# First norm by halves with smaller weight pieces, first scores by pairs, left norm inside the projection, tokens laid out by partition

## The edit

- Prefix tokens are copied in two halves, and their norm goes by halves: statistics, root, transposes, high and low part, and the first output tile's products, 256 tokens at a time.
- The first layer's weights come as four pieces of 256 columns instead of two of 512, each one output tile; ScalarE makes the four high parts, VectorE the low ones. The sum behind the flag reads the low part for these. The own tokens are loaded after two weight pieces.
- The norm of the own tokens (B) is made by GpSimd, and TensorE transposes it after all four tiles of the first layer for A, where it did so after two.
- The scores of the first chunk go pair by pair, each after its own query tile; the keys' part of chunk 1 on VectorE moves between the two masks of chunk 0.
- The norm of the left tokens is transposed inside the projection, the first tile of the left half comes ahead of the projection's transposes, and part of a hidden layer stands where unread transposes stood.
- The last product goes to two banks, one for each 128 tokens, and is stored by two queues. Tokens lie in memory as the partitions hold them, on the way in and out; the host rearranges them.

```diff
-    PIECES = [(0, FH), (FH, H1), (H1, H1 + 2 * FH), (H1 + 2 * FH, H2), (H2, H2 + 2 * FH), (H2 + 2 * FH, W3), (W3, WCOLS)]
+    PIECES = [(k * FH // 2, (k + 1) * FH // 2) for k in range(4)] + [(H1, H1 + 2 * FH), (H1 + 2 * FH, H2), (H2, H2 + 2 * FH), (H2 + 2 * FH, W3), (W3, WCOLS)]
     NPC = len(PIECES)
...
             for p in ps_:
                 place(("Q", p), turn(), "phi" if clipped_by_pool(("Q", p)) else "relu", ("Q", p))
-        place_norm("A", 6)
-        place_first("A", (0, 1))
-        place_norm("B", 7)
-        place_first("A", (2, 3))
-        place_first("B")
+        for h in range(2):
+            place(("T", "A", h), 6 + h, "lo_A", h)
+        place_first("A")
+        place_norm("B", 6)
+        place_first("B", (0, 1, 2))
         place("flag", 7, "flag", "flag")
+        place_first("B", (3,))
         place_hidden("H1", "A")
         place_hidden("H1", "B", (0, 1))
...
                 place(("OT", n, j), turn(), "out_lo", (n, j))
         place(("proj", 1), turn(), "proj_rows", 1)
         place_norm("tL", 6)
+        place_first("L", (0,))
         place(("rows", 1), turn(), "y", 1)
-        place_first("L")
+        place_first("L", (1, 2, 3))
         place_norm("fR", 7)
         place_hidden("F1", "R")
...
         place_hidden("H1", "R", (3,))
         place_hidden("H2", "R")
-        place_last("W3", "R")
+        for q in (2, 3):
+            place(("W3", q), turn(), "scaled_rows", q)
         HIDDEN = ("H1", "H2", "F1")
         gates = [j for j in jobs if j[0] == "g"]
...
-        HI_BY_ACT = (1,)
+        HI_BY_ACT = (0, 1, 2, 3)
         signal("w_hi_act", HI_BY_ACT)
         signal("w_hi", [k for k in range(NPC) if k not in HI_BY_ACT])
-        LO_BY_POOL = (1,)
-        signal("w_lo_pool", LO_BY_POOL)
-        signal("w_lo", [k for k in range(NPC) if k not in LO_BY_POOL])
-        SUM_BY_DVE = (3, 5)
-        signal("sum_dve", SUM_BY_DVE)
-        signal("sum_act", [k for k in range(NPC) if k not in SUM_BY_DVE])
+        signal("w_lo", range(NPC))
+        SUM_BY = {4: "sum_dve", 7: "sum_dve"}
+        sum_by = [SUM_BY.get(k, "sum_act") for k in range(NPC)]
+        for name in ("sum_dve", "sum_act"):
+            signal(name, [k for k in range(NPC) if sum_by[k] == name])
...
-            for u, name in enumerate(("x_prefix", "x_own")):
-                sp.dma_start(x_tok[u][:, :, :], t[name].rearrange("(q p) d -> p q d", p=P)).then_inc(in_x[u], 16)
+            for h in range(2):
+                own = slice(2 * h, 2 * h + 2)
+                sp.dma_start(x_tok[0][:, own, :], t["x_prefix"].rearrange("p (q d) -> p q d", d=D)[:, own, :]).then_inc(in_first[h], 16)
             for k, (a, b) in enumerate(PIECES):
                 sp.dma_start(w_raw[:, a:b], t["ternary"][:, a:b]).then_inc(in_w[k], 16)
-                if k == 0:
+                if k == 1:
+                    sp.dma_start(x_tok[1][:, :, :], t["x_own"].rearrange("p (q d) -> p q d", d=D)).then_inc(in_own, 16)
+                if k == 2:
                     sp.dma_start(sc[:, :], t["vectors"]).then_inc(in_v, 16)
             for k in ATTN:
...
-            for U in "LR":
-                sp.wait_ge(*done("added", ("W3", U)))
-                sp.dma_start(out.rearrange("(q p) d -> p q d", p=P)[:, half_tokens(U), :], x_tok[1][:, half_tokens(U), :])\
-                    .then_inc(out_done, 16)
-            sp.wait_ge(out_done, 32)
+            sp.wait_ge(*done("added", ("W3", "L")))
+            sp.dma_start(out.rearrange("p (q d) -> p q d", d=D)[:, half_tokens("L"), :], x_tok[1][:, half_tokens("L"), :]).then_inc(out_done, 16)
+            sp.wait_ge(*done("last_added", "last_added"))
+            sp.dma_start(out.rearrange("p (q d) -> p q d", d=D)[:, 2, :], x_tok[1][:, 2, :]).then_inc(out_done, 16)
+            sp.wait_ge(out_done, 48)
...
+            def first_norm(h):
+                pe.wait_ge(*done("xn_A", h))
+                transposes(("T", "A", h), [xn[0][:, q, :] for q in (2 * h, 2 * h + 1)])
+            def first_in_halves():
+                hi, lo = norm_parts("A")
+                to = {x: use((x, "A", 0)) for x in "gv"}
+                for h in range(2):
+                    own = slice(h * HALF, (h + 1) * HALF)
+                    pe.wait_ge(*done("lo_A", h))
+                    for x, w in (("g", W1), ("v", W2)):
+                        cols = slice(w, w + P)
+                        ins = two_or_three(to[x][:, own], 3, [(cols, hi[:, own], lo[:, own], None)])
+                        if h:
+                            ins.then_inc(*finished((x, "A", 0)))
...
+            def hidden_layer(kind, U, terms, ms=range(KT), ks=range(KT)):
                 w, source = {"H1": (H1, "v"), "H2": (H2, "H1")}[kind]
                 hi, lo = ah[U][dst(source)], al[U][dst(source)]
                 ahead = [m for m in ms if m < 2] if len(ms) > 1 else []
-                order = [(m, k) for k in range(KT) for m in ahead]
+                order = [(m, k) for k in ks for m in ahead]
                 order += [(m, k) for m in ms if m not in ahead for k in range(KT)]
                 to = {}
                 for m, k in order:
                     if k == 0:
                         to[m] = use((kind, U, m), WIDTH[U])
+                    elif m not in to:
+                        to[m] = bank((kind, U, m), WIDTH[U])
...
                 hi, lo = ah[U][dst("H2")], al[U][dst("H2")]
-                job = ("W3", U)
-                b = use(job, HALF)
-                for k in range(KT):
+                rows = [use(("W3", q), P) for q in (2, 3)]
+                for k in range(KT - 1):
...
                         for q in range(2):
-                            ins = nc.tensor.matmul(b[:, q * P:(q + 1) * P], x[:, k, q * P:(q + 1) * P], w[:, cols], start=(k == 0 and j == 0 and q == 0),
-                                                   stop=(k == KT - 1 and j == terms - 1), skip_group_check=True)
-                ins.then_inc(*finished(job))
+                            nc.tensor.matmul(rows[q], x[:, k, q * P:(q + 1) * P], w[:, cols], start=(k == 0 and j == 0), stop=False)
+                k = KT - 1
+                cols = slice(W3 + k * P, W3 + (k + 1) * P)
+                pe.wait_ge(*done("gelu_hi", ("H2", U, k)))
+                for x, w in ((hi, wh), (hi, wl))[:terms - 1]:
+                    for q in range(2):
+                        nc.tensor.matmul(rows[q], x[:, k, q * P:(q + 1) * P], w[:, cols], start=False, stop=False)
+                pe.wait_ge(*done(low_by(("H2", U, k)), ("H2", U, k)))
+                for q in range(2):
+                    nc.tensor.matmul(rows[q], lo[:, k, q * P:(q + 1) * P], wh[:, cols], start=False, stop=True).then_inc(*finished(("W3", q + 2)))
...
-                pe.wait_ge(*done("phi", ("Q", PR - 1)))
+                if n == 0:
+                    to = [use(("S", n, h)) for h in range(2)]
+                    for p in range(PR):
+                        pe.wait_ge(*done("phi", ("Q", p)))
+                        for h in range(2):
+                            for m, rows in enumerate(pair_rows):
+                                ins = nc.tensor.matmul(to[h][pair_rows[1 - m], p * DH:(p + 1) * DH], kf[rows, p, h * DH:(h + 1) * DH],
+                                                       qf[rows, p, h * DH:(h + 1) * DH], start=True, stop=True)
+                            if p == PR - 1:
+                                ins.then_inc(*finished(("S", n, h)))
+                    return
...
+                    if k == 2 * len(parts) // 3 - 1:
+                        between()
...
                         block_first("L")
                     outputs_t(n)
                 unread(7, ("proj", 1))
-                projection(1)
-                norm("tL")
+                projection(1, lambda: norm("tL"))
+                first("L", terms, (0,))
                 rows(1)
-                unread(2, ("g", "L", 0))
-                first("L", terms)
+                first("L", terms, (1, 2, 3))
                 unread(6, ("T", "fR"))
                 norm("fR")
-                unread(8, ("F1", "R", 0))
+                hidden_layer("H1", "L", terms, (0, 1), (0,))
+                unread(4, ("F1", "R", 0))
                 block_first("R")
-                hidden_layer("H1", "L", terms, (0, 1))
+                hidden_layer("H1", "L", terms, (0, 1), (1, 2, 3))
                 hidden_layer("H1", "L", terms, (2,))
                 block_last("R")
                 hidden_layer("H1", "L", terms, (3,))
...
                 last_by_tokens("R", terms)
             pe.wait_ge(*done("ident", "ident"))
-            unread(38, ("T", "A"))
-            norm("A")
-            unread(8, ("g", "A", 0))
+            unread(22, ("T", "A", 0))
+            first_norm(0)
+            unread(3, ("g", "A", 0))
+            first_norm(1)
+            unread(3, ("g", "A", 0))
             weights_ready((0,), 3)
-            first("A", 3, (0, 1))
+            first_in_halves()
+            weights_ready((1,), 3)
```

(199 more changed lines are left out.)

18 lines of the change are left out of this document (7 added, 11 removed).

## What the kernel has to compute

```python
x = x + 0.5 * ffn(layernorm(x))
x = x + attn(layernorm(x))
x = x + 0.5 * ffn(layernorm(x))

def ffn(x):          # hidden width 512; every weight is -1, 0 or 1, with a scale for each output
    h = silu(tlin(x, w1, s1)) * tlin(x, w2, s2)
    h = gelu(tlin(h, h1, sh1))
    h = gelu(tlin(h, h2, sh2))
    return tlin(h, w3, s3)

def attn(x):         # 16 heads of 64
    x = x + linear_attention(layernorm(x, g1, b1)) @ Wo   # phi = elu + 1, causal, running sums of K V
    return x + gelu(layernorm(x, g2, b2) @ Wf1) @ Wf2
```

## The kernel as it stood

| | |
|---|---|
| time, median of 3 runs | 176.57 us |
| the profiled execution's own time | 176.31 us |
| its span, slowest core | 174.5 us |
| TensorE (PE) busy | 164.8 us, 94% |
| VectorE (DVE) busy | 123.4 us, 71% |
| ScalarE (ACT) busy | 119.6 us, 69% |
| GpSimd (POOL) busy | 67.0 us, 38% |
| chain that ended last, by engine | PE 71%, ACT 10%, DVE 7%, issue 5%, DMA 3%, POOL 2% |
| GpSimd, 11.10 to 23.00 us / 23.00 to 54.00 us | 7.55 us / 25.91 us busy |

### Profiler output for the unedited kernel

How to read it: one execution, slowest core, us unless ns; L and a number is a source line. 1 busy time by engine, 2 the same in 40 slices (tenths; PEclk the granted TensorE clock), 3 DMA queues, 4 the chain that set the end, 5 groups by cost and what they waited for, 6 DMA issues and landing times.

```text
span 174.5 us, 4177 instructions; the slowest of 8 cores (173.4 to 174.5 us)
## 1 busy us (share of the span) xinstructions
PE 164.8 (94%) x1641; PEld 140.4 (80%) x1641; DVE 123.4 (71%) x259; ACT 119.6 (69%) x238; POOL 67.0 (38%) x68
## 2 busy tenths in 40 slices
PE   6979999999999999999978999999999998999992
PEld 6968678888777777878767988998998887988991
DVE  0899999999547959956559697685496587258312
ACT  3168769698868699595997456449973167867870
POOL 2445699999653504124300000003240136355330
PEclk9999999999999999999999999999999999999999
DMA  6899940000000000000432703501400000000001
GB/s 115 200 304 287 361 139 0 0 2 0 0 4 0 0 0 0 4 0 16 112 92 47 166 6 74 117 0 25 101 4 4 0 6 0 0 0 4 30 2 34
DMA packets 7204, 9.83 MB, mean 56 GB/s; under 512 B 912, under 2 KB 4624, under 8 KB 7184
## 3 DMA queue, kind: packets, MB, share of 16 engines
q1 hardware_dynamic: 7184, 9.55, 20.6%
HBM read 6.11 MB, written 0.26 MB: 36 GB/s over the span
## 4 chain that ended last, share of the span: by engine, by line
PE 71%; ACT 10%; DVE 7%; issue 5%; DMA 3%; POOL 2%; POOLq 0%; SPq 0%; ACTq 0%
PE banks L653 20%; PE banks L606 13%; PE banks L620 8%; PE banks L599 7%; PE banks L741 6%; PE banks L802 5%; PE banks L784 5%; PE banks L823 4%; DMA x_tok<-in_x_own 3%; PE banks L708 2%; ACT ee L1010 1%; PE banks L594 1%; ACT rr L1012 1%; ACT fullLR L996 1%; DVE nh L1204 1%
## 5 line engine op out<-in xcount | busy, mean ns | idle before, releaser
L1517 POOL TENSOR_TENSOR alB<-fullAB,ahB 128x512 fp32r<-128x512 f32 x11 | 17.1, 1569 | 6.8 <-ACT ahB L997 5.6
L1517 POOL TENSOR_TENSOR alA<-fullAB,ahA 128x512 fp32r<-128x512 f32 x10 | 17.9, 1809 | 3.5 <-DVE ahA L1271 2.1
L1010 ACT ACTIVATE ee<-banks 128x512 f32<-128x512 f32 x24 | 14.7, 620 | 6.1 <-PE banks L606 4.4
L996 ACT ACTIVATE fullAB<-banks,sc 128x512 f32<-128x512 f32 x16 | 11.0, 690 | 5.9 <-PE banks L653 5.9
L1517 POOL TENSOR_TENSOR alL<-fullLR,ahL 128x256 fp32r<-128x256 f32 x13 | 9.5, 732 | 12.9 <-ACT ahL L997 9.6
L1316 DVE SCALAR_TENSOR_TENSOR kt<-ee,rr 128x512 f32<-128x512 f32 x16 | 10.8, 688 | 4.7 <-ACT rr L1012 4.6
L606 PE MATMUL banks<-wah,nh 128*128 128x512 f32 x32 | 13.5, 421 | 0.1
L1505 POOL TENSOR_TENSOR root_fL<-spread_fL,power 128x2 f32<-128x2 f32 x1 | 0.7, 726 | 32.6 <-DVE spread_fL L1182 32.6
L741 PEld LDWEIGHTS banks<-vt,kt 64*64 64x64 f32 (+1 forms) x352 | 11.5, 135 | 1.9 <-issue 1.1
L1012 ACT ACTIVATE rr<-banks 128x512 f32<-128x512 f32 x21 | 13.0, 619 | 0.0
L653 PE MATMUL banks<-ahA,wh 128*128 128x512 f32 x32 | 12.8, 400 | 0.2 <-issue 0.2
(11 more groups left out here) (216 smaller groups left out, 502.0 us busy)
## 6 DMA issues: line engine op xcount, KB each, us to landing
vs<-vt SPq DMA_DIRECT2D x16, 130.0 KB, 2.4
w_raw<-in_ternary SPq DMA_DIRECT2D x4, 512.0 KB, 9.3
a_raw<-in_attn SPq DMA_DIRECT2D x4, 512.0 KB, 14.1
w_raw<-in_ternary SPq DMA_DIRECT2D x3, 256.0 KB, 6.2
qo<-qf SPq DMA_DIRECT2D x3, 256.0 KB, 3.1
f_raw<-in_plain SPq DMA_DIRECT2D x1, 512.0 KB, 16.1
x_tok<-in_x_prefix SPq DMA_DIRECT2D x1, 256.0 KB, 3.7
x_tok<-in_x_own SPq DMA_DIRECT2D x1, 256.0 KB, 5.1
```

What stands on the lines that cost most here:

```text
L996: nc.scalar.activation(kept_full(job), src, ACT.Gelu, **scale).then_inc(*step("gelu_full", job))
L1010: nc.scalar.activation(ee[k % NE][:, :], bank(job), ACT.Exp).then_inc(*step("exp", job))
L1517: nc.gpsimd.tensor_tensor(al[U][dst(kind)][:, m, :], kept_full(job), ah[U][dst(kind)][:, m, :].bitcast(F32), ALU.subtract).then_inc(*step( ...
```

## Forecast, written ahead of the run

The prediction took TensorE, busy for 94% of the span, to bound the kernel. Its terms summed as 0.8 (start) + 0.5 (scores) + 0.3 (left norm) + 0.1 (last output) = 1.7 us, so 174.9 us, range 173.2 to 176.3.

## Measured

The edit cost 4.2% of the run time.

The changed kernel took 184.03 us (median of four runs, 183.62 to 184.10) against 176.55 us, a ratio of 1.0417 with a 95% interval of 1.0395 to 1.0439: 7.5 us slower.

The account below looks back on a forecast made before the run.

Parts of the forecast that it names:

- The forecast gain: Whole kernel: 0.8 + 0.5 + 0.3 + 0.1 = 1.7 us saved; chance of faster 0.83.
- The first product comes near 7.8 us: Start: copying tokens by halves and loading the second set later brings the first product from 11.13 to near 7.8 us.
- The second norm is uncovered: Start: nothing covers the second norm after A's first layer, about 2.3 us of idle TensorE; about 1.1 us remains.
- GpSimd's low parts cap the gain: First stage: GpSimd makes low parts back to back and hardly starts earlier, so 0.8 us is counted.
- The strongest way to slower: First stage: uncovered norm and later GpSimd start make low parts about 1.5 us late, 177.5 us; chance of slower 0.11.
- Scores by pairs give 0.5 us: First scores: end about 1.7 us earlier, but masks wait for query copies with keys' work between them; 0.5 us counted.
- The left norm inside the projection gives 0.3 us: Projection: 1.04 us of filler gives way to needed products, but right rows come slightly later; 0.3 us.
- The split last output is worth 0.1 us: Kernel's end: splitting the last output saves about 0.1 us.

Follow-up runs that it names:

- the mended kernel: The changed kernel with the left-norm part undone, VectorE's first-layer order mended and three small scale operations ahead of the first gate: 176.86 us, ratio 1.0025.

## Afterwards

### Why the prediction was wrong

The cause of the loss is the order of work in two places where VectorE releases what TensorE needs. A stands for the prefix tokens, B for the core's own, H1 and H2 for the two hidden layers.

**First stage, about 4 us.** With the left-norm part undone the kernel took 180.97 us. With VectorE's work reordered as well it took 176.86 us: the gate of A's third tile and a weight cast ahead of the second norm's low part, the fourth gate ahead of two sums, and three small operations on the scales ahead of the first gate. Nothing else was changed between these two, and that is 4.1 us of the 7.5 us, or 3.9 us when each is set against the kernel before that was run beside it (ratios 1.0245 and 1.0025). The reordered gates alone gave 1.5 to 1.7 us, with the left norm undone or in; the three small operations, moved after that, gave 2.4 to 2.6 us (by the ratios or the times). No run moved them alone.

**Left norm, 3.1 us.** With that part alone undone the changed kernel took 180.97 us in place of 184.03 us. Moving only four H1 products back behind the right half gave 2.75 us of it. In the changed kernel the step from the projection's first product to the right half's first one took 12.06 us on the slowest core, where the clock then fell to 0.50, and 11.46 us on a core that kept 1.00; before it took 8.86 us. So the wait is most of this loss, and the clock some 0.6 us.

The kernel with both mended still has the halved first norm, the scores by pairs and the layout, and is at 1.0025 of the time before, so 0.4 us of the loss remains. The forecast gain does not show even there: its first H1 product comes at 23.6 us (median of the cores), against 23.2 us before.

Point by point:

- *The first product comes near 7.8 us in place of 11.13.* It came at 8.07 us: right.
- *The second norm is uncovered and costs 2.3 us of idle TensorE, so 1.1 us remain.* By its own numbers 3.3 less 2.3 leaves 1.0 us, which changes nothing here. The gap was sized well (15.0 to 17.22 us) but another wait was left out: products of A waited 0.6 us for ScalarE's first gate, at 12.44 us where it had been at 12.18. The second norm's first product came at 17.22 us; before, the products of B began at 17.26 us. Nothing of the start was left.
- *GpSimd's low parts cap the gain, and 0.8 us is kept.* This is the step that failed most, by sign: in its place the first stage lost about 4 us. It watched GpSimd and TensorE, and took VectorE's queue as able to follow. VectorE waited 1.83 us at the second norm's low part with a ready gate behind it, put a cast and a sum of 3.0 us ahead of the next gate, and took three small operations into its busiest time. On the slowest core TensorE waited 1.81 us for a bank, ran from 24.4 to 30.0 us at the 1.2 GHz level, and began H1 3.36 us late. The lower clock is not the whole of it: two cores that kept 1.00 there began H1 2.5 and 1.9 us later than before (25.7 and 25.5 us), and then waited 2.1 us for VectorE's low parts of H2.
- *The strongest way to slower was named: a norm that nothing covers and low parts 1.5 us late, for 177.5 us.* The place was right, but not the mechanism or the size, and the left norm, 3.1 us of the loss, was not in it. GpSimd began its low parts 3.0 us later (17.59 us, before 14.61), but in the mended kernel it begins them at 17.90 us and that kernel is only 0.4 us over the time before, so GpSimd's late start was not the main cause. There TensorE waits 0.8 us for GpSimd's low parts.
- *Scores by pairs give 0.5 us, since the masks wait for the query copies and the keys stand between them.* The mechanism was right and the size about twice what the rows show. From the end of the last query tile to the first outputs it is 6.08 us (92.78 to 98.86); before 6.35 us (88.92 to 95.27): 0.27 us. The scores themselves ended only about 1 us sooner after that tile, not 1.7 us, as TensorE was still at the keys of chunk 1 until 91.9 us. No run undid this part alone.
- *The left norm inside the projection gives 0.3 us, filler giving way to needed products.* Wrong by sign. The prediction compared the work of filler and product and did not ask which bank the product needs. Banks go round in turn: the early H1 products got the banks of the last gate tile, which VectorE frees only after it has made the right norm's low part. So the right half's first product, whose low part was ready at 148.10 us, ran at 151.15 us, and with the four products moved back behind it, it ran at 148.24 us. The unread transposes in their place go to the bank of the right half's first product and added no wait.
- *The split last output is worth 0.1 us.* Not borne out. From the last product's end to the end of the span it is 3.8 us (178.51 to 182.3); before 3.2 us (171.33 to 174.5). The store from ScalarE's queue landed after 2.3 us, the one from SyncE's after 1.7 us. In the mended kernel the same step is 3.4 us. No run undid this part alone, so its share of the remaining 0.25% is argued only.

The slow casts and small operations have a pattern in the rows: in the changed kernel a cast of 128x1024 took 1.78 us at 19.09 us, while GpSimd was at its subtractions, and 0.68 us at 24.87 us, begun while GpSimd was idle; the product of two small tiles took 1.20 us at 28.53 us, beside GpSimd's subtractions, in place of 0.16. The Trainium skill's page "SBUF — State Buffer", section "Who interferes with whom", says that VectorE's casts can take a port pair that it shares with GpSimd, that whichever issues first keeps it for its whole instruction while the other is blocked, that VectorE's operations with two inputs from SBUF contend with a GpSimd instruction that reads SBUF, and that its reductions do not contend on trn2. These rows agree in part: a reduction took 1.21 us at 20.79 us beside GpSimd, and 1.20 us at 22.58 us with GpSimd mostly idle. But in the mended kernel the small product took 0.16 us at 12.40 us, while GpSimd was at its normalisation (12.27 to 15.43 us), so GpSimd at work beside it is not enough. No run here separated GpSimd's share.

### What to carry to other kernels

When products are brought forward, follow the queue of each engine that must release their banks, not only the engine that computes them: an engine that works in order passes its wait at one operation on to all that is ready behind it. Before filler is replaced by useful work, look up which bank that work takes and who reads that bank last: a product waiting at the head of the queue also stops what is ready behind it. A wait may cost more than itself (here 1.81 us of waiting was followed by 5.6 us at half the clock on two cores), so after each change read the granted clock of every core, and not only the waits.

### What was not expected of the hardware

The clock's part differed from core to core in one and the same run: after the same waits, two cores stood at about 0.50 from 24.4 to 30.0 us, three at 0.78, and one had its low stretch earlier (0.55 from 17.2 to 20.9 us), while two kept 1.00 there and fell later. The spans of the eight cores went from 179.0 to 182.3 us; before from 173.4 to 174.5 us. The Trainium skill's page "TensorE: Matmul & The Clock Gate", section "What's actually happening", says that the array's clock has a low and a high level and follows how busy TensorE has been. The trace agrees with the two levels, and on the slowest core with a fall after idle time (1.24 us busy of 3.50, then 0.50). But core 0 was busy for 1.30 us of the same 3.50 and kept 1.00 behind it, so idle time alone does not tell which core falls, or when.

On GpSimd one normalisation of 128x128 took 0.79 us (four of them 3.14 us); VectorE needed 0.34 to 0.35 us for one in this kernel.
